# Four graph layers on one core: one logarithm per eight slots, the sort, the ranks and the sums spread over the engines in another way

## Chip, cores and metric

One Trainium2 chip, one of its cores. The metric is the device time of one launch in microseconds. Before the change the median of three runs is 1530.24 us (1530.18 to 1530.9).

## The reference

128 graphs of 128 nodes with 64 features pass through four layers. Each layer first applies a LayerNorm and a ReLU (`h`), and its result is added to `x`.

```python
h = jnp.maximum(_layernorm(x), 0.0)
# layer 0, Chebyshev:  z0 = h, z1 = A h, z_k = 2 A z_(k-1) - z_(k-2)
x = x + sum(z_k @ theta[k] for k in range(4))
# layer 1, degree-normalised:  row_sum = sum(A + I), d = row_sum ** -0.5 where row_sum > 0
x = x + relu(d[:, None] * ((A + I) @ (d[:, None] * (h @ W))))
# layer 2, attention:  cos = h h^T / (|h||h|^T + 1e-7)
x = x + softmax(beta * cos + mask(cos < 0) + 10 * A) @ h
# layer 3:  for each pair (i, j):  e = exp(-10 (A_ij - centre_k) ** 2), k < 150
#   w = ssp(ssp(e @ W1 + b1) @ W2 + b2),  ssp(v) = softplus(v) - log 2
x = x + h * sum_j w_ij
```

`A` is the adjacency. Most of its entries are zero, and the others lie between 0.05 and 0.158.

## The kernel before

Four graphs make a tile, so there are 32 tiles; the work on one is called a period here. Nodes stand on the 128 partitions. In the last layer `w` is the same for every zero entry, so the kernel keeps only what is not zero: VectorE sorts each row of the adjacency, eight values at a time (`sort_max`, `sort_remove`), into `TOP` = 56 slots. It counts the entries of each row (`counts`); TensorE compares the counts of all rows (`delta`), VectorE makes ranks and permutations of that (`ranks`, `perms`), and TensorE brings the rows into the order of their counts (`rank_parts`, `permT`). Long rows need many slots, short ones few; `BLOCKS` lists how many rows take part in which slots. This makes 9 units of 512 columns per tile.

A unit passes through a pipeline: `arg` (TensorE) forms the exponents of 32 radial functions, `rbf` (ScalarE) their exponential, `layer1` (TensorE) the first product, `exp1` and `log1` (ScalarE) its softplus, `layer2` (TensorE) the second product, `exp2` (ScalarE) its exponential, `tree` (VectorE, two steps) and `product` (GpSimd) multiply the values of four slots. One logarithm of the product (`log2`, ScalarE) then stands for four. `sum_slots` and `close_sums` add the logarithms, `sT_mm` and `sperm` bring them back into the order of the nodes, `combine` closes the tile.

The banks `ps_arg`, `ps_v1`, `ps_v2` between TensorE and ScalarE are single: `layer1` waits for `exp1` of the unit before, `layer2` for `exp2` of the unit before. The buffers `t2` between VectorE and GpSimd are double.

Beside the units run the other layers, as steps: those of layers 0 and 1 for the next tile (`adjT`, `hT_`, `cheb` of orders 3 to 0, `row_sums`, `degrees`, `hw`, `gcn_mm`), those of layer 2 for the present one (`h2T_mm`, `nT_mm`, `D_mm`, `dots`, `cosines`, `logits`, `row_max`, `shift`, `pT_mm`, `att_mm`), the sort for the tile after the next, the last sums for the tile before. `ps_a` belongs to layers 0 and 1, `ps_b` to layer 2, `ps_rank` to ranks and last sums.

Each engine executes in the order in which its instructions are written. The tables `PE_AT`, `ACT_AT`, `DVE_AT`, `POOL_AT` say in which of 36 slots of a period (four per unit) a step stands. The first four tiles and the last two are written out; the 26 between run in a hardware loop whose body holds two tiles (`periods`, `e.Fori`).

Of the kernel before, what the change touches and what calls it, by code (L numbers as in the profile page):

```python
# [54 lines left out]
QH = COLS // 4  # L55
LQ_PARTS = 3
# [71 lines left out]
def adjacency_layers(nc, x, adj, theta, wk, beta, w1, b1, w2, b2, c32, c16, out):  # L128
# [6 lines left out]
    with ExitStack() as ctx:  # L135
# [1398 lines left out]
```

## Time and profile before

| | |
|---|---|
| median of the runs | 1530.24 us |
| the profiled execution | 1529.8 us, span 1528.0 us |
| TensorE busy | 1428.0 us, 93% |
| VectorE busy | 1393.0 us, 91% |
| ScalarE busy | 1325.9 us, 87% |
| GpSimd busy | 738.5 us, 48% |
| TensorE's granted clock | 0.996 |

The page names an engine PE, DVE, ACT or POOL (TensorE, VectorE, ScalarE, GpSimd), and a line by its number in the kernel. An f32 product stands in the records as more than one MATMUL. Three engines are nearly full, so the shares alone do not tell which one the others wait for; the pace of a tile and each engine's gaps within it do.

### The profile page before, as it was taken

Reading aid. Unit: us, or ns where it says so; the run is one execution under the profiler, and the core shown is the slowest. Engines: PE = TensorE matmul, PEld = TensorE weight load, DVE = VectorE, ACT = ScalarE, POOL = GpSimd, SP = SyncE. Lnnn points to the kernel's source line nnn. Section 1 sums busy time; section 2 is a strip of 40 time slices with the busy share of each in tenths; the row PEclk is TensorE's granted clock in tenths of the full one; section 3 lists DMA queues with packets and bytes.
Section 4 is the critical chain, followed back from the end, with each engine's and each line's share of the span. In section 5 each row is a group of like instructions: output and inputs, shape, how many; then the busy total and the mean of one; then the engine's idle time right before and its main releaser. Section 6 shows DMA issues by size and latency. Waiting matters only on the chain.

```text
span 1528.0 us, 32587 instructions
## 1 busy us (share of the span) xinstructions
PE 1428.0 (93%) x9135; PEld 814.8 (53%) x9135; DVE 1393.0 (91%) x5655; ACT 1325.9 (87%) x1767; POOL 738.5 (48%) x1009
## 2 busy tenths in 40 slices
PE   3899999999999999999999999999999999999995
PEld 2555555555555555555555555555555555555542
DVE  7699999989999998999999999898999989999864
ACT  1499999989989899898989989899898989989995
POOL 1344555455455454555455455454555455445443
PEclk9999999999999999999999999999999999999998
DMA  1000000000000000000000000000000000000000
GB/s 48 11 18 22 5 22 18 22 22 21 11 14 17 21 21 21 10 14 18 21 21 21 11 14 17 21 21 21 7 17 18 21 21 21 11 15 17 11 12 15
DMA packets 61828, 27.30 MB, mean 18 GB/s; under 512 B 36880, under 2 KB 61456, under 8 KB 61712
## 3 DMA queue, kind: packets, MB, share of 16 engines
q1 hardware_dynamic: 61712, 26.20, 6.1%
q14 instruction: 97, 0.79, 0.2%
q8 instruction: 19, 0.31, 0.1%
HBM read 13.60 MB, written 12.58 MB: 17 GB/s over the span
## 4 chain that ended last, share of the span: by engine, by line
PE 51%; issue 17%; DVE 14%; ACT 12%; POOL 6%; DVEq 0%; ACTq 0%; POOLq 0%
PE ps_v L848 18%; PE ps_v L840 10%; PE ps_a L872 4%; PE ps_a L881 4%; ACT wbuf L627 4%; PE ps_arg L830 3%; DVE srt_w L1132 3%; ACT hbuf L622 3%; DVE srt L1125 3%; POOL prod L536 2%; POOL rstd L498 2%; ACT sbuf L617 2%; ACT lq L637 2%; DVE t L1322 1%; PE ps_b L974 1%
## 5 line engine op out<-in xcount | busy, mean ns | idle before, releaser
L848 PE MATMUL ps_v<-hbuf,w2bd 128*128 128x512 f32 x1152 | 553.1, 602 | 18.5 <-ACT wbuf L627 18.5
L536 POOL TENSOR_TENSOR prod<-t 128x256 f32<-128x256 f32 x288 | 215.1, 747 | 314.6 <-DVE t L1326 314.6
L617 ACT ACTIVATE sbuf<-ps_v,b1c 128x1024 f32<-128x1024 f32 x288 | 327.2, 1136 | 29.0 <-PE ps_v L840 28.9
L627 ACT ACTIVATE wbuf<-ps_v 128x1024 f32<-128x1024 f32 x288 | 302.5, 1050 | 37.7 <-PE ps_v L848 36.7
L840 PE MATMUL ps_v<-ebuf,w1z 64*128 64x512 f32 x1152 | 327.1, 644 | 6.1 <-ACT sbuf L617 4.4
L622 ACT ACTIVATE hbuf<-sbuf 128x1024 f32<-128x1024 f32 x288 | 313.9, 1090 | 0.8
L848 PEld LDWEIGHTS ps_v<-hbuf,w2bd 128*128 128x128 f32 x1152 | 196.4, 190 | 166.2 <-issue 164.6
L494 POOL TENSOR_TENSOR sq<-xc 128x256 f32<-128x256 f32 x128 | 86.6, 677 | 346.4 <-DVE xc L1210 346.4
L1326 DVE SCALAR_TENSOR_TENSOR t<-wbuf,einv,t 128x512 f32<-128x512 f32 x288 | 226.1, 785 | 0.2
L830 PEld LDWEIGHTS ps_arg<-ranked,c16s 128*128 128x128 f16 x1792 | 82.8, 98 | 216.8 <-issue 193.3
L613 ACT ACTIVATE ebuf<-ps_arg 128x512 f32<-128x512 f32 x288 | 180.2, 626 | 6.3 <-PE ps_arg L830 6.3
L840 PEld LDWEIGHTS ps_v<-ebuf,w1z 64*128 64x128 f32 x1152 | 87.6, 185 | 162.7 <-ACT ebuf L613 86.4
L1132 DVE MATCH_REPLACE8 srt_w<-srt,srt_w 128x128 f32<-128x128 f32 x640 | 168.8, 273 | 0.0
L1125 DVE MAX8 srt<-srt_w 128x8 f32<-128x128 f32 x768 | 166.5, 279 | 0.4
L1322 DVE TENSOR_SCALAR t<-wbuf,einv 128x512 f32<-128x512 f32 x288 | 140.1, 487 | 22.9 <-ACT wbuf L627 21.2
L498 POOL TENSOR_TENSOR rstd<-var,expo 128x4 f32<-128x4 f32 x128 | 140.3, 1103 | 18.3 <-DVE var L1217 18.2
L637 ACT ACTIVATE lq<-prod 128x768 f32<-128x768 f32 (+2 forms) x96 | 139.6, 1454 | 3.0 <-POOL prod L536 3.0
L830 PE MATMUL ps_arg<-ranked,c16s 128*128 128x128 f16 (+6 forms) x1792 | 126.6, 202 | 0.0
L872 PE MATMUL ps_a<-th,hT 128*128 128x128 f32 x512 | 106.3, 300 | 16.4 <-ACT b3x L651 15.1
L872 PEld LDWEIGHTS ps_a<-th,hT 128*128 128x128 f32 x512 | 81.4, 195 | 53.1 <-issue 26.8
L545 POOL TENSOR_TENSOR sT<-sT,lq 128x8 f32<-128x8 f32 (+5 forms) x224 | 87.1, 389 | 17.7 <-POOL sT L545 0.2
L1333 DVE TENSOR_REDUCE sT<-lq 128x256 f32<-128x1792 f32 x32 | 64.4, 2013 | 2.7 <-ACT lq L637 2.7
(179 smaller groups left out, 2393.5 us busy)
## 6 DMA issues: line engine op xcount, KB each, us to landing
adj_t<-in_adj SPq DMA_DIRECT2D x32, 256.0 KB, 2.9
x_t<-in_x SPq DMA_DIRECT2D x32, 128.0 KB, 2.8
x_h<-x SPq DMA_DIRECT2D x32, 128.0 KB, 1.7
x_h<-h SPq DMA_DIRECT2D x32, 128.0 KB, 1.7
out<-ofin SPq DMA_DIRECT2D x32, 128.0 KB, 2.0
c32s<-in_table SPq DMA_DIRECT2D x1, 387.0 KB, 5.0
c16s<-in_table SPq DMA_DIRECT2D x1, 384.0 KB, 4.5
thin<-in_L_gnn_theta SPq DMA_DIRECT2D x2, 64.0 KB, 2.4
```

The source lines that it names most:

```text
L536: pool.tensor_tensor(prods[:, :, 128 * u:128 * u + 128], n[:, :, 0, :], n[:, :, 1, :], ALU.mult).then_inc(prod_done, 1)
L613: act.activation(e_of(j), ps_arg[:, :], ACT.Exp).then_inc(e_done, 1)
L617: act.activation(sbuf1[q][:, :], ps_v1[:, :], ACT.Exp, bias=b1c[:, 0:1]).then_inc(s1_done, 1)
L622: act.activation(hbuf[q][:, :], sbuf1[q][:, :], ACT.Ln, bias=1.0).then_inc(h_done, 1)
L627: act.activation(wbuf[q][:, :], ps_v2[:, :], ACT.Exp).then_inc(w_done, 1)
L830: m = pe.matmul(ps_arg[:, 128 * i + c:128 * i + c + r], c16s[:, H_ARGW + 128 * j:H_ARGW + 128 * j + 128], ranked[p][:, n, 0:r], start=True ...
L840: m = pe.matmul(ps_v1[:, 512 * i:512 * i + 512], w1z[k, i, :], e_of(u)[k, :], start=True, stop=True)
L848: m = pe.matmul(ps_v2[:, r], w2bd[:, :], hbuf[q][:, r], start=True, stop=True)
L872: return pe.matmul(ps_a[:, 128 * h:128 * h + 128], hT[:, h, :], w, start=True, stop=stop)
L1125: m = dve.max(srt[:, g, 8 * r:8 * r + 8], (srt_w if r else adj_t[p])[:, g, :])
L1132: m = dve.match_replace(srt_w[:, g, :], srt[:, g, 8 * r:8 * r + 8], (srt_w if r else adj_t[p])[:, g, :], 0.0)
L1326: dve.scalar_tensor_tensor(out=b, in0=w[:, :, 0:2, :], scalar=einv[:, 0:1], in1=a, op0=ALU.add, op1=ALU.mult)\
```

## The change

- The products of two neighbouring units are multiplied once more on GpSimd (`fold_done`), so that one logarithm stands for eight slots. There are two logarithms per tile instead of three, over 636 columns per half instead of 1152. `sum_slots` on VectorE goes; `close_sums` on GpSimd adds all parts.
- `sort_remove` no longer finds and replaces eight values: it compares each entry with the smallest of the eight and multiplies by the outcome.
- The checks become elementwise running maxima (`top`, `most`) and a count of entries (`count_adj`, `count_sum`).
- `ranks` is one comparison over four graphs; TensorE sums it (`rank_mm`), and `perms` reads the ranks out of PSUM.
- `cheb2` has a 65th column of ones times one half, so that the row sums come out of the product; `row_sums` goes.
- LayerNorm adds epsilon on GpSimd (`eps4`), without the division by 64, and factors of 8 are put in elsewhere. In layer 1 the ReLU is applied to the transposed centred input, and the scale joins the degree factor (`degree_scale`, `dscale`).
- `h2` lies in `h2o` beside its ones; its transposes are four of 64 channels. `norm_rows` goes to GpSimd. The adjacency is loaded a second time (`load_again`) in place of the tenfold copy.
- The four tables of slots are written anew. The products of `layer2` are as they were.

```diff
-LQ_PARTS = 3
+QF = 512
+QE, QG, QEND = QF, QF + 120, QF + 124
+QH = QF + 128
+LQ_PARTS = 2
...
-PE_AT = {"adjT": 0, "delta": 5, "h2T_mm": 8, "hT0": 9, "cheb3": 10, "cheb2": 10, "rank_parts0": 11, "cheb1": 12,
+PE_AT = {"adjT": 0, "delta": 5, "rank_mm": 9, "hT0": 9, "cheb3": 13, "h2T_mm": 13, "cheb2": 14, "nT_mm": 15,
...
             def ln_power(ln, v, a, o):
+                pool.wait_ge(ln["var"], v)
+                pool.tensor_tensor(a[:, :], a[:, :], eps4[:, :], ALU.add).then_inc(ln["vareps"], 1)
...
+            def norm_rows(T, k, p):
+                pool.wait_ge(nT_done, T + 1)
+                pool.tensor_tensor(nTm[:, :, :], nT[:, :].unsqueeze(1).broadcast_to([G, G, 128]),
+                                   c32s[0:G, C_NMASK:C_NMASK + 512].rearrange("b (g m) -> b g m", g=G), ALU.mult)\
+                    .then_inc(nTm_done, 1)
...
             def product(t, u, q, prods):
...
+                if u % 2 == 0:
+                    pool.tensor_tensor(prods[:, :, j], a, b, ALU.mult).then_inc(prod_done, 1)
+                else:
+                    upto(pool, fold_done, 5 * t + u // 2)
+                    pool.tensor_tensor(odd[:, :, :], a, b, ALU.mult).then_inc(prod_done, 1)
+                    pool.wait_ge(prod_done, v)
+                    r = 128 if u < 7 else 112
+                    j = slice(128 * (u // 2), 128 * (u // 2) + r)
+                    pool.tensor_tensor(prods[:, :, j], prods[:, :, j], odd[:, :, 0:r], ALU.mult).then_inc(fold_done, 1)
+                if u == 8:
+                    pool.wait_ge(prod_done, v)
+                    for o, x, c, r in ((QE, odd, 112, 16), (QE + 80, prods, QE + 112, 8), (QG, prods, QG + 4, 4)):
+                        m = pool.tensor_tensor(prods[:, :, o:o + r], prods[:, :, o:o + r], x[:, :, c:c + r], ALU.mult)
+                    m.then_inc(fold_done, 1)
...
             def log2(T, k, p, i):
...
-                a, b = ((0, 3), (3, 7), (7, 9))[i]
-                act.wait_ge(prod_done, 9 * T + b)
-                upto(act, sred_done, T - 1)
+                a, b, n = ((0, 256, 2), (256, QEND, 5))[i]
+                act.wait_ge(fold_done, 5 * T + n)
                 upto(act, stail_step, TAIL * (T - 1))
...
-            def row_sums(T, k, p):
-                pe.wait_ge(x1_done, T + 1)
-                for g in range(G):
-                    m = pe.matmul(ps_a[:, g:g + 1], adj_tr[:, g, :], onesc[:, :], start=True, stop=True)
-                m.then_inc(rs_done, 1)
...
+            def rank_mm(T, k, p):
+
+                pe.wait_ge(later_done, T + 1)
+                for g in range(G):
+                    m = pe.matmul(ps_rank[:, g:g + 1], later[:, g, :], ones16[:, :], start=True, stop=True)
+                m.then_inc(rank_done, 1)
...
             def sort_remove(T, k, p, r):
                 dve.wait_ge(sort_step, SORT_STEPS * T + 2 * r + 1)
-                dve.memset(gate[:, :], 0.0)
                 for g in range(G):
-                    m = dve.match_replace(srt_w[:, g, :], srt[:, g, 8 * r:8 * r + 8], (srt_w if r else adj_t[p])[:, g, :], 0.0)
+                    v = (srt_w if r else adj_t[p])[:, g, :]
+                    m = dve.scalar_tensor_tensor(out=srt_w[:, g, :], in0=v, scalar=srt[:, g, 8 * r + 7:8 * r + 8], in1=v,
+                                                 op0=ALU.is_lt, op1=ALU.mult)
                 m.then_inc(sort_step, 1)
...
-            def sum_slots(T, k, p):
-
-                dve.wait_ge(lq_done, LQ_PARTS * (T + 1))
-                upto(dve, sT_pe, T)
-                dve.tensor_reduce(sT[:, :, :], lq[p][:, :, 0:7 * 128].rearrange("k h (r j) -> k h r j", j=7),
-                                  AX.X, ALU.add).then_inc(sred_done, 1)
```

TensorE before, from the h2 transposes (`ps_b<-c32s,h`) over `cheb3` and `cheb2` (`ps_a<-th,hT`, `ps_a<-b3x,adj_tr`), with `layer2` (`ps_v<-hbuf,w2bd`) and `layer1` (`ps_v<-ebuf,w1z`) between:

```order
L957 MATMUL ps_b<-c32s,h 128x128 x2
L866 MATMUL ps_a<-c32s,hcur 128x128 x2
L848 MATMUL ps_v<-hbuf,w2bd 128x512 x2
L872 MATMUL ps_a<-th,hT 128x128 x3
L881 MATMUL ps_a<-b3x,adj_tr 128x64 x2
L872 MATMUL ps_a<-th,hT 128x128
L881 MATMUL ps_a<-b3x,adj_tr 128x64 x2
L924 MATMUL ps_rank<-perm,parts 32x128 x16
L840 MATMUL ps_v<-ebuf,w1z 128x512 x2
```

The same place after the change:

```order
L913 MATMUL ps_a<-c32s,hcur 128x128 x2
L963 MATMUL ps_rank<-ones,later 128x1 x4
L894 MATMUL ps_v<-hbuf,w2bd 128x512 x2
L886 MATMUL ps_v<-ebuf,w1z 128x512 x2
L876 MATMUL ps_arg<-ranked,c16s 128x128 x4
L919 MATMUL ps_a<-th,hT 128x128 x2
L1007 MATMUL ps_b<-c32s,h2o 64x128 x4
L894 MATMUL ps_v<-hbuf,w2bd 128x512 x2
L919 MATMUL ps_a<-thz,hT 128x130
L929 MATMUL ps_a<-b3x,adj_tr 128x65 x2
L919 MATMUL ps_a<-thz,hT 128x130
L929 MATMUL ps_a<-b3x,adj_tr 128x65 x2
```

`cheb3` (the first two `th,hT` rows) and `cheb2` stood next to each other; now the h2 transposes and a `layer2` stand between them, and `rank_mm` (`ps_rank<-ones,later`) is new.

GpSimd before, around the products of two units (`prod<-t`) in the first half of a period:

```order
L528 TENSOR_TENSOR nrm<-n,half 128x4
L536 TENSOR_TENSOR prod<-t_0 128x2x128
L523 TENSOR_TENSOR h2o<-h,h2o 128x4x64
L509 TENSOR_TENSOR adj_0<-adj_t,ten 128x512
L536 TENSOR_TENSOR prod<-t_1 128x2x128
L494 TENSOR_TENSOR sq<-xc 128x256
L541 TENSOR_TENSOR sT<-sT,kmat 128x256
```

The same place after the change (`nTm` is what `D_mm` on TensorE waits for, the rows with `lq` and `sT` are `close_sums`):

```order
L560 TENSOR_TENSOR nrm<-n,half 128x4
L574 TENSOR_TENSOR odd<-t_0 128x256
L578 TENSOR_TENSOR prod<-prod,odd 128x2x128
L550 TENSOR_TENSOR nTm<-nT,c32s 4x512
L571 TENSOR_TENSOR prod<-t_1 128x2x128
L588 TENSOR_TENSOR lq<-lq 128x2x256
L591 TENSOR_TENSOR sT<-lq 128x256
L593 TENSOR_TENSOR sT<-sT,kmat 128x256
```

A unit's product is followed by its fold, and `norm_rows` stands behind both.

VectorE before, at the end of a period, across the turn of the loop (`nz<-srt` is the first row of `counts`):

```order
L1326 SCALAR_TENSOR_TENSOR t_0<-wbuf,einv,t_0 128x512
L1182 TENSOR_SCALAR junk,bad<-ps_rank,c32s,bad 128x4
L1259 SCALAR_TENSOR_TENSOR gcn<-ps_a,dinv 128x256
L1262 TENSOR_TENSOR x_0<-x,gcn 128x256
L1143 TENSOR_SCALAR nz<-srt 128x224
```

The same place after the change:

```order
L1296 SCALAR_TENSOR_TENSOR gcn<-ps_a,dinv 128x256
L1299 TENSOR_TENSOR x_0<-x,gcn 128x256
L1357 SCALAR_TENSOR_TENSOR t_0<-wbuf,einv,t_0 128x512
L1227 TENSOR_TENSOR most<-most,ps_rank 128x4
L1183 SCALAR_TENSOR_TENSOR srt_w<-srt_w,srt 128x128 x4
L1174 MEMSET gate 128x1
L1176 MAX srt<-srt_w 128x8 x4
L1261 SCALAR_TENSOR_TENSOR h_1<-xc,rstd 128x256
L1196 TENSOR_SCALAR nz<-srt 128x224
```

The last replacement and the last maximum of the sort, and h4, have moved in ahead of the period's end.

## Rows read from the trace of the kernel before

**Rows 1.** One tile's instructions, `shift`: duration least/median/most in ns, first and last start.

```profile
L1300 DVE TENSOR_TENSOR lsh<-logit,rmax x32: 684/692/695, 87.4 to 1496.2; 128x512 f32<-128x512 f32 x32
```

**Rows 2.** Busy time of each engine between two starts of `shift`.

```profile
core 0: us, PE busy (x) PEld busy (x) DVE busy (x) ACT busy (x) POOL busy (x), PEclk, DMA share, GB/s
132.26:177.27 45.01, 43.85 (x286) 25.05 (x285) 43.09 (x177) 41.30 (x56) 22.95 (x31) 1.00 0.07 19
726.04:770.66 44.62, 43.48 (x285) 24.85 (x284) 43.16 (x178) 40.90 (x55) 22.95 (x31) 1.00 0.06 18
770.66:817.69 47.03, 44.58 (x287) 25.25 (x286) 43.19 (x177) 41.74 (x58) 22.94 (x31) 1.00 0.06 17
862.32:953.96 91.64, 87.96 (x571) 50.10 (x570) 86.25 (x352) 82.56 (x111) 45.90 (x62) 1.00 0.06 18
```

**Rows 3.** TensorE in order of time: start, duration, tile, idle time before and its releaser.

```profile
705.64 0.44 PE L957 MATMUL ps_b<-c32s,h 128*128 128x128 f32 x2 [0.34 <-DVE h L1221]
...
708.94 0.38 PE L872 MATMUL ps_a<-th,hT 128*128 128x128 f32 x1 [0.47 <-ACT b3x L651]
...
741.32 0.70 PE L840 MATMUL ps_v<-ebuf,w1z 64*128 64x512 f32 x2 [0.23 <-ACT sbuf L617]
...
743.67 0.67 PE L848 MATMUL ps_v<-hbuf,w2bd 128*128 128x512 f32 x1 [0.44 <-ACT wbuf L627]
...
792.96 0.23 PE L912 MATMUL ps_rank<-c16s 128*128 128x128 f16 x1 [0.96 <-POOL diag L503]
```

**Rows 4.** TensorE in order of time: starts of steps and of what follows them.

```profile
712.05 0.44 PE L872 MATMUL ps_a<-th,hT 128*128 128x128 f32 x2
...
713.39 0.27 PE L963 MATMUL ps_b<-c32s,nrm 128*4 128x128 f32 x1
...
722.15 0.95 PE L887 MATMUL ps_a<-onesc,adj_tr 128*128 128x1 f32 x8
723.02 0.70 PE L840 MATMUL ps_v<-ebuf,w1z 64*128 64x512 f32 x2
...
750.68 0.39 PE L957 MATMUL ps_b<-c32s,h 128*128 128x128 f32 x2
750.90 0.38 PE L866 MATMUL ps_a<-c32s,hcur 128*128 128x128 f32 x2
...
793.64 1.94 PE L848 MATMUL ps_v<-hbuf,w2bd 128*128 128x512 f32 x4
```

**Rows 5.** VectorE at the turn of the loop: waits in total, and one in time.

```profile
DVE nz L1143 <- issue: 32.9, 12, 3.0
...
788.45 0.28 DVE L1143 TENSOR_SCALAR nz<-srt 128x224 f32<-128x224 f32 x1 [2.69 <-issue]
```

**Rows 6.** Groups of instructions: shapes, count, busy us, mean ns, idle before.

```profile
L1333 DVE TENSOR_REDUCE sT<-lq 128x256 f32<-128x1792 f32 x32 | 64.4, 2013 | 2.7 <-ACT lq L637 2.7
L637 ACT ACTIVATE lq<-prod 128x768 f32<-128x768 f32 (+2 forms) x96 | 139.6, 1454 | 3.0 <-POOL prod L536 3.0
L622 ACT ACTIVATE hbuf<-sbuf 128x1024 f32<-128x1024 f32 x288 | 313.9, 1090 | 0.8
L1132 DVE MATCH_REPLACE8 srt_w<-srt,srt_w 128x128 f32<-128x128 f32 x640 | 168.8, 273 | 0.0
L1221 DVE SCALAR_TENSOR_TENSOR hcur<-xc,rstd 128x256 f32<-128x256 f32 x64 | 26.8, 418 | 0.1
```

**Rows 7.** Groups of instructions of GpSimd.

```profile
L536 POOL TENSOR_TENSOR prod<-t 128x256 f32<-128x256 f32 x288 | 215.1, 747 | 314.6 <-DVE t L1326 314.6
L509 POOL TENSOR_TENSOR adj<-adj_t,ten 128x512 f32<-128x512 f32 x32 | 33.4, 1042 | 0.0
```

**Rows 8.** GpSimd and VectorE in order of time, and the group of the latter.

```profile
700.13 1.03 POOL L503 TENSOR_TENSOR diag<-c16s,cnt 128x512 f16<-128x512 f16 x1
700.17 1.54 DVE L1326 SCALAR_TENSOR_TENSOR t<-wbuf,einv,t 128x512 f32<-128x512 f32 x1
...
L1326 DVE SCALAR_TENSOR_TENSOR t<-wbuf,einv,t 128x512 f32<-128x512 f32 x288 | 226.1, 785 | 0.2
```

**Rows 9.** TensorE before the first tile, in order of time.

```profile
51.40 0.69 PE L866 MATMUL ps_a<-c32s,hcur 128*128 128x128 f32 x2 [1.59 <-DVE hcur L1221]
```

More of the change, by code:

```diff
@@ L75 @@
-DVE_AT = {"lnA1": 0, "counts": 0, "lnB1": 1, "ln_var_A1": 2, "max0": 3, "ln_var_B1": 3, "remove0": 4,
-    "check_sorted": 5, "ln_out_A1": 6, "ln_out_B1": 6, "ranks": 9, "norms": 9, "split_parts": 10, "perms": 10,
[5 rows of a table removed]
-POOL_AT = {"ln_square_A1": 0, "ln_square_B1": 0, "count_diag": 1, "ln_power_A1": 3, "ln_power_B1": 5,
-    "norm_square": 5, "norm_power": 9, "beside_ones": 12, "adj_times_10": 13, "ln_square_A2": 14, "close_sums": 16,
-    "degree_power": 19, "ln_power_A2": 19, "ln_square_B2": 24, "ln_power_B2": 28}
+PE_AT = {"adjT": 0, "delta": 5, "rank_mm": 9, "hT0": 9, "cheb3": 13, "h2T_mm": 13, "cheb2": 14, "nT_mm": 15,
+    "cheb1": 16, "D_mm": 16, "cheb0": 17, "rank_parts0": 17, "dots": 18, "rank_parts1": 20, "hT1": 23, "sT_mm": 25,
+    "pT_mm": 25, "hw": 25, "att_mm": 27, "sperm": 29, "permT": 31, "gcn_mm": 31}
@@ new lines @@
+ACT_AT = {"copy_adjT": 9, "copy_hT0": 12, "twice_b3": 17, "copy_h2T": 17, "twice_b2": 18, "copy_nT": 18, "log21": 19,
+    "log_D": 21, "recip_D": 21, "copy_ranked0": 21, "copy_ranked1": 26, "exp_logits": 27, "copy_hT1": 27,
+    "copy_pT": 28, "copy_sR": 29, "log20": 35, "copy_permT": 35}
+DVE_AT = {"counts": 0, "lnA1": 0, "lnB1": 0, "ln_var_A1": 2, "count_adj": 3, "ranks": 5, "ln_out_A1": 5,
+    "ln_var_B1": 8, "split_parts": 9, "ln_out_B1": 9, "max0": 10, "norms": 10, "remove0": 12, "max1": 13,
+    "remove1": 14, "perms": 16, "cheb_d1": 16, "max2": 17, "remove2": 18, "max3": 20, "cosines": 21, "cheb_x1": 21,
+    "degrees": 21, "logits": 22, "row_max": 23, "shift": 24, "remove3": 25, "ln_var_A2": 26, "max4": 26,
+    "remove4": 27, "attend": 29, "combine": 30, "max5": 30, "ln_var_B2": 30, "gcn_y": 30, "gcn_x2": 34, "remove5": 35,
+    "check_ranked": 35, "max6": 35, "ln_out_B2": 35}
@@ L87, in tables @@
+POOL_AT = {"ln_square_A1": 0, "count_diag": 0, "ln_square_B1": 0, "ln_power_A1": 1, "ln_power_B1": 4,
+    "norm_square": 5, "norm_power": 6, "norm_rows": 12, "close_sums": 15, "degree_power": 19, "ln_square_A2": 21,
+    "ln_power_A2": 22, "ln_square_B2": 24, "degree_scale": 24, "count_sum": 30, "ln_power_B2": 31}
 def tables():
@@ L185, in adjacency_layers @@
         adj_tr = sb("adj_tr", [128, G, N])
-        adj10 = [sb(f"adj10_{p}", [128, G, N]) for p in range(2)]
+        adj_c = [sb(f"adj_c{p}", [128, G, N]) for p in range(2)]
         ln_sum = sb("ln_sum", [128, G])
@@ L427, in _ @@
             load(*of(0, 1))
+            load_again(*of(0, 0))
             def period(k, p, nxt, nxt2):
@@ L554, in _ @@
             ln_power(lnA, 1, var, rstd)
-            adj_times_10(*t0)
+            count_sum(*t0)
+            degree_power(*t0)
             ln_square(lnA, 2, xc, sq)
-            degree_power(*t0)
             ln_power(lnA, 2, var, rstd)
+            degree_scale(*t0)
             def period(k, p, nxt, nxt2):
@@ L580, in steps @@
                         at("ln_power_A2", ln_power, lnA, 2 * t + 4, var, rstd)
+                        at("degree_scale", degree_scale, *n)
+                        at("count_sum", count_sum, *n)
                     if not first:
@@ L994, in _ @@
             delta(*t0)
+            pe.wait_ge(wz_done, WZ)
+            rank_mm(*t0)
             pe.wait_ge(consts_in, N_CONST)
@@ L1401, in _ @@
             sort_round(*of(0, 1), 5)
-            degree_inv(*t0)
-            ln_out(lnA, 2, xc, rstd, hcur[:, :, :])
             gcn_y(*t0)
```

314 lines of the change are left out of this document (159 added, 155 removed), and 5 rows, old and new, of the table DVE_AT.

## The prediction

> **What bounds the kernel now.** I read the page's busy times first: TensorE, VectorE and ScalarE are all near 90%, so shares do not say who sets the end. Then I took the pace from tile to tile, and then TensorE in order of time.
>
> The instruction that subtracts the row maximum (`shift`) runs once per tile: 32 times, from 87.4 to 1496.2 us [rows 1]. The windows run from one such start to the next: a tile in the part written out takes 45.01 us, in the loop 44.62 and 47.03 us in turn, 91.64 us per turn of two tiles [rows 2]. So a tile costs about 45.4 us on average, and only 87 us before the first and 32 us after the last are something else.
>
> In the short tile (44.62 us) TensorE is busy 43.48, VectorE 43.16, ScalarE 40.90, GpSimd 22.95 [rows 2]: two engines are nearly full. TensorE's own idle spots are few [rows 3]: 0.47 us for `twice_b3` (third Chebyshev product doubled and copied) every tile, 0.23 us for the first exponential's bank, 0.44 us for the second exponential; in a tile that follows the loop's turn also 0.34 us for h2 and 0.96 us for `diag` from GpSimd. From the h2 transposes at 705.64 to the next ones at 750.68 are 45.04 us [rows 3, 4]; without 0.47 + 0.23 + 0.44 these are 43.90 us of TensorE work. That is what a tile cannot go under as the work stands.
>
> The long tiles have another cause. At the turn of the loop VectorE stands still for 2.69 us ahead of `counts`, with no semaphore to blame; this happens 12 times, 32.9 us in all [rows 5]. VectorE has 1.5 us of air per tile, so it never makes that good: 47.03 - 44.62 = 2.41 us per turn come through to the pace, `diag` being late at 792.96 as one sign of it. TensorE and ScalarE show no such gap there.
>
> So the bound is TensorE's 43.90 us, plus what VectorE's fullness adds: about 1.1 us in every tile and 2.4 more at 12 turns.
>
> **The change, part by part, per tile.**
>
> *TensorE.* The row sums as four products of their own go: from 722.15 to 723.02 they hold the engine for 0.87 us [rows 4]. In their place stands a 65th column in `cheb2`, below 0.02 us. The h2 transposes become four of 64 channels instead of two of 128: the two took 0.22 us start to start (750.68 to 750.90), so +0.22 us. `rank_mm` is new: four f16 products with one column. The twelve f16 products of `delta` take 0.68 us (792.96 to 793.64) [rows 3, 4], so four take +0.23 us; bounds 0.1 and 0.35. Sum -0.42 us: 43.90 becomes 43.48 us. Layer two is the same two products per unit, at the same price.
>
> *TensorE's waits.* The orders show `cheb3` and `cheb2` next to each other before and layer two between them after, so the 0.47 us is covered if ScalarE reaches `twice_b3` within that step (the first exponential and the one of the distances precede it; I count the cover as just enough). The other short waits are for ScalarE, and there most is removed: three logarithms per tile, 1.454 us on average, 4.36 us in all (139.6 over 32) [rows 6], two of them writing with a stride. 1,272 elements per partition are left with unit stride; at 1090 ns per 1024 [rows 6] that is 1.35 us, at most two full ones or 2.18. So -3.0 us (-2.2 to -3.1), and ScalarE has 5 to 6 us of air instead of 3.7. I keep 0.2 us of waits per tile (0 to 1.0): 43.7 us.
>
> *VectorE.* `sum_slots` goes: 2.01 us. So does the second LayerNorm output of layer two, 0.42 us [rows 6] (its centred input is transposed directly, the scale joins the degree factor). `norm_rows` and `degree_inv` go to GpSimd, the additions of epsilon too, the two running maxima shrink, four row counts become one comparison. The sort's 24 replacements (273 ns each beside a load of values) become 24 compare-and-multiply with two inputs. No row shows one of 128x128: between the 273 ns of the replaced and the 418 ns of a 128x256 of the same kind [rows 6]. I take about 280 ns without the load, a gain near 1 us; the high end would be a loss of 2 us. Together VectorE loses about 5 us of work (2.4 us on the two certain rows alone, less the 2 us, up to 6). 43.2 becomes about 38 us.
>
> What that is worth is read at the turn: 5 us of air cover a 2.69 us standstill that had none. The sort of the next tile now ends in the last slot, so `counts` comes behind it; chain to check: last exponential, four replacements, one maximum, standstill, `counts`, `diag` on GpSimd, `delta` on TensorE. Between the tile's last layer two and `delta` TensorE has about one and a half units of the nine in a tile, at 44.62 / 9 = 5.0 us each some 7.5 us. I find the chain 0.2 to 0.5 us late there: 0.4 us is left of the 2.4, so 44.1 us in the tiles that follow a turn.
>
> *GpSimd.* Added: four folds of neighbouring units and three small ones, `norm_rows`, two wide additions in `close_sums`, four epsilon additions, `degree_scale`, `count_sum`; removed: the tenfold adjacency and the copy of h2 beside ones. The folds at 747 ns and `norm_rows` for the 1042 ns of `adj_times_10` [rows 7] make about +5 us: 23 becomes 28 of 44 us. It stays off the bound, unless its order hurts (below). The second load of the adjacency lies on SyncE's queue beside a DMA share of 0.06 [rows 2], ahead of nothing urgent: 0.
>
> One rule speaks against moving work this way. In the trace `tree`'s second step started at 700.17, just behind GpSimd's `diag` (700.13, 1.03 us), and took 1.54 us, where the mean of all 288 is 785 ns [rows 8]. The Trainium skill (SBUF — State Buffer, Who interferes with whom) says that a VectorE instruction with two SBUF inputs and a GpSimd instruction that reads SBUF exclude each other for a whole instruction. By that rule, the trace agrees, the 24 new two-input instructions are exposed where the old ones, with one input, were not. What it would cost is worked out as the first rival.
>
> *Start and end.* Before the first tile TensorE waits 1.59 us for hcur at 51.40 [rows 9], a wait that the direct transpose removes; with the row sums, the sort's cheaper rounds and two LayerNorm steps less I take -5 us (-2 to -8). In the tail `sum_slots` goes and folds, additions and a longer flag come: 0 (-1 to +3).
>
> **Sum**, against the profiled execution's own 1529.8 us. Twelve turns of two tiles: 91.64 - (43.7 + 44.1) = 3.84 us each, -46.1. Five tiles written out: 45.01 - 43.7 = 1.3 each, -6.5. The last two intervals, in which TensorE has less to do (no tile follows): -1.5 for both. Start -5, tail 0. Total -59.1, so 1470.7 us; the profiled execution lies 0.4 us under the median of the runs, so 1471.
>
> **Rivals.**
>
> *VectorE stays bound.* If each of the six groups of new two-input instructions meets one GpSimd instruction, that is 6 x 0.747 = 4.5 us, and the air is gone. Then a normal tile still gains TensorE's part (44.62 to 43.9), but the standstill comes through whole: 12 turns x 1.44 = 17, 5 x 1.1 + 5 at the start = 10, so 27 us gained: 1503. For: the meeting in rows 8, and GpSimd 5 us busier. Against: a mean of 785 ns leaves room for few such meetings today, though GpSimd is busy half the time. A half-way case, with the standstill half visible, is 1485 to 1495.
>
> *TensorE without any gap.* All waits vanish, 43.48 us everywhere: 12 x (0.22 + 0.62) + 5 x 0.22 = 11 us less, 1460. For: every other engine gets air. Against: single-buffered banks of layers one and two still hand over between ScalarE and TensorE.
>
> *Slower: TensorE waits for GpSimd's `norm_rows`.* `D_mm` now waits for a product that stands in GpSimd's queue behind `nrm`, an odd product and its fold, and waits itself for ScalarE's copy of the norms. TensorE cannot pass it: `rank_parts0`, `cheb0`, layer two stand behind. It has `cheb1` (712.05 to 713.39, 1.34 us) [rows 4] as cover. Late by copy 0.3, odd and fold 1.5, `norm_rows` 1.04, two exclusions 1.5, it comes 4.3 - 1.3 = 3 us late: 43.7 + 3 = 46.7 us per tile, 31 x 1.3 = 40 us above today's 45.4, less 5 at the start: 1565. It decides against the change from 1.9 us of new wait per tile (59.1 / 31). Against: by my reading the queue there is done about 1 us ahead of `cheb1`'s end.
>
> **How the numbers follow.** Forecast 0.72 (own range 1461 to 1484); no gap at all 0.06; VectorE bound or half-way 0.14; GpSimd's order costs something 0.08, of which 0.06 ends slower. Range 1452 to 1500. Below 0.2% (3 us) a run does not tell a change from none: faster 0.92, same 0.02, slower 0.06.
>
> **What would show it.** Right: the pace view with 43.5 to 44.3 us per tile and the two kinds of tile within 0.6 us; the standstill ahead of `nz` still about 2.7 us, TensorE busy over 97% between; VectorE near 38 us per tile; no wait of TensorE on GpSimd beyond `diag`. Wrong: tiles that still alternate by 2 us (VectorE not relieved), a row of TensorE waiting for `nTm`, a compare-and-multiply far above 300 ns, or ScalarE ahead of TensorE's layer two again.

## The result, and the profile after

The changed kernel takes 1579.86 us (median of four runs, 1578.61 to 1580.52) against 1530.21 us (four runs, 1530.15 to 1530.9): ratio 1.0322, 95% interval 1.0309 to 1.0335. It is slower by 3.2%; forecast was 1471 us, faster. The profiled execution has a span of 1576.8 us and a mean granted clock of 0.944.

The page after: busy time, share of the span, instructions of each engine.

```profile
span 1576.8 us, 31296 instructions
PE 1470.6 (93%) x9071; PEld 833.5 (53%) x9071; DVE 1402.1 (89%) x4066; ACT 1237.8 (78%) x1703; POOL 949.9 (60%) x1365
```

ScalarE has lost 88 us, as meant. TensorE is busy 43 us longer though it does less, and VectorE 9 us longer though `sum_slots` and more are gone. The two kinds of tile, between starts of `shift` (line 1331 now), which answer to [rows 2]:

```profile
749.83:797.01 47.18, 45.72 (x283) 26.05 (x282) 43.53 (x126) 37.98 (x54) 29.45 (x43) 0.93 0.08 22
797.01:845.08 48.07, 45.27 (x285) 24.88 (x284) 43.67 (x127) 39.30 (x55) 30.21 (x43) 0.96 0.08 23
```

Read the columns in turn: the tile takes 47.2 and 48.1 us (44.62 and 47.03 before); TensorE 45.7 and 45.3; VectorE 43.5 and 43.7, as full as before, where 38 were forecast; ScalarE 38 to 39; GpSimd 29 to 30 instead of 23. The granted clock is 0.93 and 0.96, where it was 1.00.

The two ends together are 4.4 us shorter: the first `shift` starts at 85.4 us (87.4 before) and behind the last one, at 1547.4, come 29.4 us (31.8 before). So the whole loss lies in the tiles.

Who waits on TensorE, in total, times and longest, and VectorE's largest wait of that kind, which answers to [rows 5]:

```profile
PE ps_rank L973 <- DVE perm L1245: 44.9, 29, 1.7
PE ps_rank L954 <- POOL diag L525: 16.8, 13, 10.8
DVE nz L1196 <- issue: 25.6, 12, 2.3
```

The first row is new: in 29 tiles TensorE waits for `perms`. It stands in time like this (start, duration, tile, idle before):

```profile
782.89 0.56 PE L929 MATMUL ps_a<-b2x,adj_tr 128*128 128x64 f32 x4
783.38 1.12 PE L1018 MATMUL ps_b<-nTm,nT 4*128 4x512 f32 x2
785.96 0.62 PE L973 MATMUL ps_rank<-perm,parts 128*32 128x128 f16 x16 [1.46 <-DVE perm L1245]
...
787.10 0.95 PE L929 MATMUL ps_a<-d,adj_tr 128*128 128x64 f32 x4
...
789.12 3.73 PE L894 MATMUL ps_v<-hbuf,w2bd 128*128 128x512 f32 x4
```

TensorE in stretches of one microsecond there (busy, granted clock, DMA share, GB/s):

```profile
785.00:786.00 1.00, 0.04 (x4) 0.98 0.00 0
786.00:787.00 1.00, 1.00 (x18) 0.50 0.00 0
791.00:792.00 1.00, 1.00 (x3) 0.50 0.00 0
792.00:793.00 1.00, 1.00 (x3) 0.60 0.00 0
793.00:794.00 1.00, 1.00 (x10) 1.00 0.00 0
```

Behind the norm product (`D_mm`, line 1018, whose operands fill four of 128 rows) and the gap, every product takes about twice its time: `cheb0`'s group of four 0.95 us instead of 0.56, four products of layer two 3.73 us instead of 1.94 [rows 4]. The clock is at 0.50 (1.2 instead of 2.4 GHz) for 6.8 us here. In the 29 tiles with this wait, of 1.27 to 1.71 us, it falls every time, for 6.8 us in 19 of them and for 3.4 us in ten: 164 us in all. At half the clock TensorE does half the work, so the wait is followed by a second cost of up to 82 us, 2.8 us per tile.

What VectorE and GpSimd do ahead of it:

```profile
778.12 1.13 DVE L1183 SCALAR_TENSOR_TENSOR srt_w<-adj_t,srt 128x128 f32<-128x128 f32 x4
...
780.85 2.15 DVE L1183 SCALAR_TENSOR_TENSOR srt_w<-srt_w,srt 128x128 f32<-128x128 f32 x4
781.14 1.44 POOL L550 TENSOR_TENSOR nTm<-nT,c32s 4x512 f32<-4x512 f32 x1 [0.49 <-ACT nT L726]
...
783.59 2.32 DVE L1245 TENSOR_SCALAR perm<-c16s,ps_rank 128x128 f16<-128x128 f16 x4
783.74 0.72 POOL L571 TENSOR_TENSOR prod<-t 128x256 f32<-128x256 f32 x1 [1.16 <-DVE t L1357]
784.42 1.26 POOL L588 TENSOR_TENSOR lq<-lq 128x512 f32<-128x512 f32 x1
```

Four compare-and-multiplies take 1.13 us in the first row, and 2.15 beside GpSimd's `norm_rows`. The four instructions of `perms` take 2.32 us beside a product and the first step of `close_sums`. The groups of such instructions over the whole run:

```profile
L1183 DVE SCALAR_TENSOR_TENSOR srt_w<-srt_w,srt 128x128 f32<-128x128 f32 x640 | 222.2, 405 | 0.4
L1245 DVE TENSOR_SCALAR perm<-c16s,ps_rank 128x128 f16<-128x128 f16 x128 | 71.9, 621 | 0.4 <-PE ps_rank L963 0.4
L1252 DVE SCALAR_TENSOR_TENSOR xc<-ln_sum,x_t 128x256 f32<-128x256 f32 x32 | 34.4, 1074 | 1.1
L1261 DVE SCALAR_TENSOR_TENSOR hcur<-xc,rstd 128x256 f32<-128x256 f32 x32 | 29.1, 909 | 0.0
```

`hcur` took 418 ns before [rows 6]; `perm` 255 and `xc<-ln_sum,x_t` 448.

### The profile page after: what moved, and what is told of

Read it like the earlier page. It is cut to its first block, busy times and chain, and to the rows that moved or that the text cites. A ratio compares the mean times of both kernels' runs of the same rounds, so it can differ in the third digit from the quotient of the medians.

```text
span 1576.8 us, 31296 instructions
## 1 busy us (share of the span) xinstructions
PE 1470.6 (93%) x9071; PEld 833.5 (53%) x9071; DVE 1402.1 (89%) x4066; ACT 1237.8 (78%) x1703; POOL 949.9 (60%) x1365
## 4 chain that ended last, share of the span: by engine, by line
DVE 42%; PE 36%; issue 16%; POOL 4%; DVEq 1%; ACT 1%; POOLq 0%; ACTq 0%
PE ps_v L894 15%; DVE srt_w L1183 7%; DVE t L1357 7%; DVE srt L1176 5%; PE ps_v L886 5%; DVE t L1353 5%; DVE perm L1245 4%; PE ps_a L919 3%; PE ps_a L929 3%; DVE ln_sum L1250 2%; PE ps_arg L876 2%; PE ps_b L1024 2%; POOL rstd L520 2%; DVE var L1257 2%; PE ps_b L1037 2%
## 5 line engine op out<-in xcount | busy, mean ns | idle before, releaser
L894 PE MATMUL ps_v<-hbuf,w2bd 128*128 128x512 f32 x1152 | 600.3, 647 | 1.4 <-ACT wbuf L678 1.4
L894 PEld LDWEIGHTS ps_v<-hbuf,w2bd 128*128 128x128 f32 x1152 | 211.1, 204 | 159.9 <-issue 156.5
L1183 DVE SCALAR_TENSOR_TENSOR srt_w<-srt_w,srt 128x128 f32<-128x128 f32 x640 | 222.2, 405 | 0.4
L571 POOL TENSOR_TENSOR prod<-t 128x256 f32<-128x256 f32 x160 | 121.7, 761 | 137.2 <-DVE t L1357 137.2
L1353 DVE TENSOR_SCALAR t<-wbuf,einv 128x512 f32<-128x512 f32 x288 | 155.2, 539 | 8.9 <-ACT wbuf L678 8.0
L518 POOL TENSOR_TENSOR var<-var,eps 128x4 f32<-128x4 f32 x128 | 57.0, 445 | 117.6 <-DVE var L1257 117.6
L574 POOL TENSOR_TENSOR odd<-t 128x256 f32<-128x256 f32 x128 | 96.1, 751 | 39.4 <-DVE t L1357 39.4
L578 POOL TENSOR_TENSOR prod<-prod,odd 128x256 f32<-128x256 f32 (+1 forms) x128 | 98.9, 773 | 10.0
L711 ACT CAST ranked<-ps_rank 128x512 f16<-128x512 f32 x64 | 37.4, 585 | 73.7 <-PE ps_rank L973 73.7
L919 PE MATMUL ps_a<-th,hT 128*128 128x128 f32 x384 | 93.8, 345 | 1.2 <-ACT b2x L705 0.5
```

The lines of the kernel that those rows point to most:

```text
L894: m = pe.matmul(ps_v2[:, r], w2bd[:, :], hbuf[q][:, r], start=True, stop=True)
L1183: m = dve.scalar_tensor_tensor(out=srt_w[:, g, :], in0=v, scalar=srt[:, g, 8 * r + 7:8 * r + 8], in1=v, op0=ALU.is_lt, op1=ALU.mult)
L1353: dve.tensor_scalar(a, w[:, :, 2:4, :], einv[:, 0:1], None, ALU.add).then_inc(t1_done, 1)
```

## The experiments

Each ran beside the kernel before on the same chip, e1 to e8 on one and e9 and e10 on another (1529.9 to 1530.2 us); ratios are to that, with a 95% interval. The theory with which they began: VectorE is late (no gain from the new sort step, GpSimd in its way), so TensorE waits for `perms`, and the wait pulls the clock down. The rival: the clock, or GpSimd alone, or the wait alone makes the loss.

**e1: `perms` earlier.** In `DVE_AT` of the changed kernel:

```diff
-    "remove1": 14, "perms": 16, "cheb_d1": 16,
+    "remove1": 14, "perms": 11, "cheb_d1": 16,
```

> The changed kernel with one number altered: perms on VectorE at slot 11 instead of 16, so that TensorE no longer stands in front of rank_parts0. Theory 1 (the wait for perms and the fall of TensorE's granted clock behind it cost about 1.6 + 3.4 us per tile): the wait and the fall go, 45 to 46 us per tile at most, time 1430 to 1500 us. Theory 2 (VectorE, busy 43.6 us per tile and held up by GpSimd, is the bound itself): the wait only moves to another VectorE product, time 1560 to 1585 us.

Measured: 1515.22 us, ratio 0.9905 (0.9889 to 0.9922), clock 0.995. One number in a table turns 3.2% slower into 1% faster. The time lies between the ranges of the two theories, and each has a part: the fall of the clock went, and the wait moved rather than went; the next one does not pull the clock down (TensorE's largest wait):

```profile
PE ps_b L1030 <- ACT pexp L740: 43.6, 29, 1.5
```

Its two kinds of tile:

```profile
765.41:811.71 46.30, 43.44 (x286) 24.36 (x284) 43.40 (x127) 39.00 (x53) 30.23 (x43) 1.00 0.08 23
811.71:856.42 44.71, 43.08 (x286) 24.31 (x284) 43.85 (x127) 38.42 (x53) 30.89 (x43) 1.00 0.08 24
```

The attention's exponentials come late because `shift` on VectorE does. In the tile of 44.71 us VectorE is busy 43.85: it now sets the pace.

**e2: the gap filled.** Ahead of `rank_parts0` seven products whose result nobody reads:

```diff
+                if j == 0 and not (isinstance(T, int) and T == 0):
+                    pe.wait_ge(w_done, 9 * (T - 1) + 4)
+                    for _ in range(7):
+                        pe.matmul(ps_v2[:, 0:512], id16, c16s[:, H_ID:H_ID + 512], start=True, stop=True)
                 pe.wait_ge(perm_done, T + 1)
```

> The changed kernel with seven f16 products of 512 columns on TensorE (about 1.5 us, written to a bank that layer two overwrites) in front of rank_parts0, in the place where TensorE stands idle for 1.45 to 1.71 us; VectorE and GpSimd unchanged. Theory 1a (the gap itself lets the granted clock fall): clock 1.00 there, the step behind 3.4 us shorter, 29 x 3.4 = about 100 us less: 1470 to 1500 us. Theory 1b (the clock falls for another reason, such as the load of the chip as a whole): the clock still falls, time 1575 to 1590 us.

Measured: 1514.71 us, 0.99 (0.9884 to 0.9917), clock 0.996. TensorE does more work and the kernel is 65 us faster, `perms` as late as it was. No fall is left in the tiles, as theory 1a had it, but its range began 15 us lower. This is the clock's share by itself: 65 us over 29 tiles are 2.2 us each; of the 2.8 us the rest is not regained, since VectorE bounds again. And e1, which takes the wait at this place away too, is no faster (1515.2 us): next to VectorE's fullness that wait as such cost nothing. A tile of this run:

```profile
721.01:765.59 44.58, 44.51 (x292) 24.91 (x292) 43.72 (x127) 38.45 (x54) 30.26 (x43) 1.00 0.09 24
```

**e3: the old replacement in the changed kernel.** `match_replace` and its `gate` again:

```diff
+                dve.memset(gate[:, :], 0.0)
                 for g in range(G):
-                    v = (srt_w if r else adj_t[p])[:, g, :]
-                    m = dve.scalar_tensor_tensor(out=srt_w[:, g, :], in0=v, scalar=srt[:, g, 8 * r + 7:8 * r + 8], in1=v,
-                                                 op0=ALU.is_lt, op1=ALU.mult)
+                    m = dve.match_replace(srt_w[:, g, :], srt[:, g, 8 * r:8 * r + 8], (srt_w if r else adj_t[p])[:, g, :], 0.0)
```

> The changed kernel with the sort's old replacement (match_replace, one input from SBUF, with its gate) in place of compare-and-multiply. If the new two-input form, held up by GpSimd, makes perms late: about 24 x 0.1 us less on VectorE per tile, perms earlier by 1 us or more, the gap in front of rank_parts0 shorter than the one that lets the clock fall, time 1480 to 1540 us. If the sort is not it, but perms itself (2.3 us for four): the gap stays above 1 us, time 1560 to 1580 us.

Measured: 1537.06 us, 1.006 (1.004 to 1.008), clock 0.961. The wait for `perms` halves to 0.75 us in all 29 tiles, and the clock falls in 19 of them, in some stretches of the run in every second one; 106 us at half the clock instead of 164. The group behind the gap takes 0.62 us where it falls, 0.41 where it stays up, behind the same product and the same gap:

```profile
767.14 0.62 PE L973 MATMUL ps_rank<-perm,parts 128*32 128x128 f16 x16 [0.76 <-DVE perm L1244]
...
815.67 0.41 PE L973 MATMUL ps_rank<-perm,parts 128*32 128x128 f16 x16 [0.75 <-DVE perm L1244]
```

So these two alone do not decide whether it falls in a given tile. The two tiles, clock 0.93 and 1.00:

```profile
731.98:778.01 46.03, 45.27 (x283) 25.88 (x281) 42.77 (x156) 37.71 (x53) 29.49 (x43) 0.93 0.08 23
778.01:824.13 46.12, 43.90 (x287) 24.65 (x285) 41.20 (x157) 39.47 (x55) 29.58 (x43) 1.00 0.08 23
```

**e4: such a gap in the kernel before.** Two slots moved there, so that `perms` comes late:

```diff
-    ... "ranks": 9, "norms": 9, "split_parts": 10, "perms": 10,
-    "sum_slots": 12, "negatives": 13, ...
+    ... "ranks": 9, "norms": 9, "split_parts": 10, "perms": 13,
+    "sum_slots": 14, "negatives": 13, ...
```

> The kernel before with two numbers altered: perms at slot 13 and sum_slots at slot 14 on VectorE, so that TensorE stands idle about 1.5 us in front of rank_parts0, with nothing else of the change. If such a gap at this place is enough to let the granted clock fall: clock 0.5 for about 7 us behind it, 4 to 5 us per tile, time 1640 to 1680 us. If it is not: the gap alone costs 1.5 us or less per tile, time 1535 to 1580 us.

Measured: 1631.76 us, 1.0665 (1.0647 to 1.0683), clock 0.981. There is no four-row product ahead of this gap. The clock falls behind all twelve gaps of 2.05 us and behind two of the three of 0.96 us in the tiles written out, never behind the other 14, of 1.01 to 1.12 us; each time for 3.4 us, half of what was expected, so the time stays 8 us under the expected range:

```profile
755.94 0.41 PE L924 MATMUL ps_rank<-perm,parts 128*32 128x128 f16 x16 [2.05 <-DVE perm L1203]
```

Stretches of two microseconds behind it (busy, clock):

```profile
756.00:758.00 2.00, 2.00 (x20) 0.61 0.00 0
758.00:760.00 2.00, 2.00 (x13) 0.53 0.00 0
```

The clock accounts for 24 us at most (14 falls of 3.4 us at half speed). The edit delayed other steps too (waits for `pexp` up to 1.1 us), so its 102 us are not the price of the gap alone.

**e5: e1 and e3 together.**

> The changed kernel with perms at slot 11 and the old one-input replacement in the sort, both. With perms at slot 11 alone a tile takes 44.7 and 46.6 us in turn, VectorE is busy 43.6 us of it and TensorE, which has 43.1 us of work, waits 1.5 us for the shifted logits. Theory 1 (VectorE is full, and the two-input form costs it about 1.5 us per tile more than the old one because GpSimd holds it up): VectorE falls to 42 us or less, the 1.5 us wait goes, 43.4 to 44.0 us per tile, time 1470 to 1495 us. Theory 2 (the two forms cost the same, 43.6 us is the rest of the work): 1510 to 1520 us.

Measured: 1463.46 us (1461.8 to 1463.62), 0.9561 (0.9544 to 0.9578), clock 0.996. It is the fastest version, 4.4% under the kernel before and 7 us under the range of theory 1:

```profile
694.92:737.53 42.61, 42.61 (x284) 24.28 (x283) 41.27 (x157) 38.17 (x53) 30.33 (x43) 1.00 0.09 25
737.53:782.86 45.33, 43.37 (x287) 24.42 (x285) 40.58 (x157) 39.02 (x55) 30.53 (x43) 1.00 0.08 24
```

In the short tile TensorE is busy for all of its 42.61 us. In the long one VectorE's standstill at the turn is still seen, as waits of 0.63 us for `diag` and 1.33 us for `hcur`. It comes in two pieces now, the second ahead of the first centred input; e3 has that piece too, e1 and the changed kernel have not, and why was not found:

```profile
DVE nz L1195 <- issue: 25.9, 12, 2.3
DVE xc L1251 <- issue: 14.6, 12, 1.4
```

**e6: only the compare-and-multiply, in the kernel before** (the reverse of e3's diff).

> The kernel before with compare-and-multiply in place of match_replace in the sort and nothing else (GpSimd busy 23 us per tile as before). If the form itself is no faster and is held up by GpSimd: VectorE busy up by 0.5 to 1.5 us per tile and the time with it, 1535 to 1580 us. If it is faster, as the prediction had it (1 us per tile): 1500 to 1528 us.

Measured: 1569.31 us, 1.0258 (1.024 to 1.0277), clock 0.995. This edit alone costs 39 us, though GpSimd has no more to do:

```profile
743.87:790.09 46.22, 43.99 (x287) 24.99 (x285) 45.22 (x147) 41.51 (x55) 23.85 (x31) 1.00 0.06 17
790.09:838.31 48.22, 44.54 (x289) 25.17 (x287) 44.77 (x147) 41.62 (x55) 24.25 (x31) 1.00 0.06 17
```

The group of the new instruction:

```profile
L1132 DVE SCALAR_TENSOR_TENSOR srt_w<-srt_w,srt 128x128 f32<-128x128 f32 x640 | 231.0, 419 | 1.4
```

VectorE has 45.2 and 44.8 us per tile instead of 43.2 [rows 2]: 1.8 us more. The mean is 419 ns beside 273 [rows 6]. The single records tell why. The 260 of these instructions with no GpSimd instruction beside them take 335 to 354 ns each, and so do most that share time with a GpSimd instruction. The exceptions are 146 that run beside parts of `close_sums` or beside a root and a product on GpSimd: 403 to 822 ns. What those take over 344 ns is 50 us, 1.6 of the 1.8 us per tile. In e5 no `match_replace` takes more than 285 ns, whatever GpSimd does.

**e7: shorter folds.** e1 with the four folds over 4 columns instead of up to 128; the odd units are left out of the sums, all but four columns of each.

```diff
                     j = slice(128 * (u // 2), 128 * (u // 2) + r)
-                    pool.tensor_tensor(prods[:, :, j], prods[:, :, j], odd[:, :, 0:r], ALU.mult).then_inc(fold_done, 1)
+                    j = slice(128 * (u // 2), 128 * (u // 2) + 4)
+                    pool.tensor_tensor(prods[:, :, j], prods[:, :, j], odd[:, :, 0:4], ALU.mult).then_inc(fold_done, 1)
```

> The changed kernel with perms at slot 11, and the four folds per tile on GpSimd over 4 columns instead of 128 (the products of the odd units are left out of the sums, so part of the result is missing); every semaphore and every other instruction as it is. It takes about 4 x 0.5 us of work off GpSimd and nothing off VectorE. If GpSimd's work holds VectorE up (rows of VectorE with two inputs from SBUF, or in its faster mode, wait while GpSimd reads): VectorE's busy time falls by 0.7 to 2 us per tile though its work is the same, time 1480 to 1505 us. If it does not: VectorE 43.6 us and 1510 to 1520 us.

Measured: 1490.54 us, 0.9743 (0.9726 to 0.976), clock 0.994. GpSimd loses 1.9 us of work per tile (mean over four tiles 30.73 in e1, 28.87 here), VectorE, whose instructions are the same, 0.8 us (43.67 to 42.88), and the run 25 us, 0.8 per tile. So here about 0.4 us of VectorE's time went with each us of GpSimd's work.

**e8: the norm product three times.** e1 with `D_mm` repeated into the same bank:

```diff
+                for _ in range(2):
+                    pe.matmul(ps_b[:, :], nT[:, :], nTm[:, :, :].rearrange("b g m -> b (g m)"), start=True, stop=True)
                 pe.matmul(ps_b[:, :], nT[:, :], nTm[:, :, :].rearrange("b g m -> b (g m)"), start=True, stop=True)\
```

> The changed kernel with perms at slot 11 and the product of the norms (4 rows of the array used, 1.05 us) done three times over, with no gap on TensorE in front of rank_parts0. It tells what lets the granted clock fall. If a busy TensorE keeps its clock whatever its products are: clock 0.99 or more, 2.1 us of work more per tile, at most 1585 us. If a product that uses 4 of 128 rows counts as little activity: the clock falls to 0.5 behind it, mean clock 0.93 to 0.97, time 1600 to 1700 us.

Measured: 1597.13 us, 1.0443 (1.0424 to 1.0462), clock 0.94. Two more products cost 82 us over e1, 2.6 us per tile, of which 2.1 were expected for the work alone. The clock is as low as the second theory had it, the time 3 us under its range. There is no gap at all here, and the clock falls all the same: from 794 to 796 us it is 0.50, and four products of layer two take 3.34 us instead of 1.94. It falls so in all 32 tiles, where with one such product and no gap (e1) it fell in one of 32.

```profile
790.77 1.98 PE L1019 MATMUL ps_b<-nTm,nT 4*128 4x512 f32 x4
792.59 1.41 PE L1020 MATMUL ps_b<-nTm,nT 4*128 4x512 f32 x2
793.93 0.62 PE L973 MATMUL ps_rank<-perm,parts 128*32 128x128 f16 x16
...
797.09 3.34 PE L894 MATMUL ps_v<-hbuf,w2bd 128*128 128x512 f32 x4
```

**e9: the norm product on all rows.** The changed kernel, `perms` in slot 16 as it was, with `nT` and `nTm` on 128 partitions, the last 124 zero:

```diff
-        nT = sb("nT", [G, 128])
-        nTm = sb("nTm", [G, G, 128])
+        nT = sb("nT", [128, 128])
+        nTm = sb("nTm", [128, G, 128])
...
+            pool.memset(nT[:, :], 0.0).then_inc(wz_done, 1)
+            pool.memset(nTm[:, :, :], 0.0).then_inc(wz_done, 1)
...
```

> The changed kernel with the norm product (D_mm) over all 128 rows of the array: its two operands have 128 partitions, of which the last 124 are zero. Its column count and the wait of about 1.5 us for perms behind it stay. Theory A, that the granted clock falls because few rows are at work in the product and none in the wait behind it: no more 0.50 behind the wait, mean clock above 0.99, the tile loses about 3.4 us until VectorE's 43.6 us with its waits bounds it, as with the filled wait: 1515 to 1530 us. Theory B, that the wait alone makes the clock fall (or that rows of zeros count as none): 0.50 for about 6 us behind it as in the changed kernel, mean clock 0.944, 1580 us.

Measured: 1539.45 us, 1.0053 (1.0038 to 1.0069), clock 0.973: between the two theories. The clock falls in 16 of the 29 tiles with the wait, where it fell in all 29 of the changed kernel, and is at half for 72 us instead of 164.

```profile
763.16 1.08 PE L1021 MATMUL ps_b<-nTm,nT 128*128 128x512 f32 x2
765.83 0.41 PE L976 MATMUL ps_rank<-perm,parts 128*32 128x128 f16 x16 [1.59 <-DVE perm L1248]
...
767.55 1.94 PE L897 MATMUL ps_v<-hbuf,w2bd 128*128 128x512 f32 x4
...
812.14 0.41 PE L976 MATMUL ps_rank<-perm,parts 128*32 128x128 f16 x16 [1.84 <-DVE perm L1248]
...
814.84 2.62 PE L897 MATMUL ps_v<-hbuf,w2bd 128*128 128x512 f32 x4
...
1044.36 0.41 PE L976 MATMUL ps_rank<-perm,parts 128*32 128x128 f16 x16 [1.60 <-DVE perm L1248]
...
1045.13 0.95 PE L932 MATMUL ps_a<-d,adj_tr 128*128 128x64 f32 x4
```

Behind 1.59 us of gap the products now run at full speed, where a gap of 1.46 us behind the four-row product halved the clock. The longer gaps are followed by a fall more often: 12 of 14 of 1.81 to 1.85 us, 2 of 5 of 1.67 and 1.68, 2 of 10 of 1.57 to 1.60; the last two rows show one of these two. So the four rows count, and the gap counts, together, but as in e3 a gap of one and the same length is followed by a fall in one tile and not in another, and what else decides was not measured. The run is 40 us faster than the changed kernel by operands full of zeros; half of the 92 us that the clock stays up longer are 46.

**e10: one step later in e5.** An attempt to shorten the wait for `hcur`:

```diff
-    ..., "ln_var_A1": 2, "count_adj": 3, "ranks": 5, ...
+    ..., "ln_var_A1": 2, "count_adj": 7, "ranks": 5, ...
```

> The best version so far (perms early, old replacement, 1463.5 us) with the count of the adjacency (count_adj, 0.67 us of VectorE) in slot 7 instead of 3, so behind hcur, for which TensorE waits 1.33 us behind each turn of the loop. Theory A, that this wait sets the long tile: it shrinks to about 0.65 us, 12 turns times 0.7 are 8 us, 1455 us. Theory B, that VectorE is as late at the next step that TensorE needs (it stood still for 2.3 and 1.35 us, and has to make that up anyway): hcur earlier, another wait longer, 1461 to 1464 us.

Measured: 1501.3 us, 0.9815 (0.9801 to 0.9828), clock 0.994: 38 us slower than e5, which neither theory had. The work is the same, the tiles take 46.4 and 44.1 us. Both together, and the mean of each engine:

```profile
sum 90.51, PE 86.76 PEld 48.67 DVE 84.31 ACT 77.38 POOL 60.59; mean PE 43.38 PEld 24.34 DVE 42.16 ACT 38.69 POOL 30.30
```

New waits, of VectorE and of TensorE:

```profile
DVE hcur L1260 <- POOL rstd L520: 17.4, 30, 0.6
PE ps_b L1030 <- ACT pexp L740: 23.1, 29, 0.8
```

In slot 3 `count_adj` had covered the time that GpSimd needs for `hcur`'s reciprocal root; now VectorE waits 0.58 us for it in 30 tiles. And the first step of `tree` takes 650 ns on average over its 288 instances instead of 512, which is 1.2 us per tile: it now meets GpSimd's instructions more often. VectorE's mean busy time goes from 40.9 to 42.2 us. The single records bear that out: 29 of these steps now run beside `norm_rows` and take 1325 ns, where in e5 those beside it took 469; 30 run beside `close_sums`, 1270 ns instead of 772; the others take what they took. That is 40 us together, the size of the whole loss; the wait adds up to 17 us, and no run separates the two.

## Why the prediction was wrong, point by point

- **TensorE's floor, 43.48 us: right in sign, too high.** Where nothing stands in its way (e5) it is 42.61. The 43.90 from which it was worked out came from a window between two h2 transposes that lies across both kinds of tile; the busy time of the short tile, 43.48 [rows 2], was the number to start from. From there the change takes 0.9 us, 0.4 forecast. Which of the three terms is off was not measured.
- **`twice_b3` covered:** right. No wait for it stands among TensorE's largest, where it was 0.47 us per tile [rows 3].
- **ScalarE, -3.0 us:** right within its bounds. 41.33 on average before, 38.74 after: -2.6.
- **VectorE, 43.2 to 38 us: this is the step that failed.** It measured 43.63. The compare-and-multiply, priced at 280 ns and a gain of 1 us, costs 1.8 us in the kernel before (e6) and 2.8 in the changed one (e1's 43.7 against e5's 40.9, both means of the two kinds of tile). Its price undisturbed was well read: four take 1.13 us. But four old ones take 1.13 us too, with their loads: those lie beside the replacement before them, so there was no gain to have, and nearly the whole cost is what the two-input form suffers beside GpSimd (e6). With the gain that did not come that is 3.8 us of the 5.6 us by which the term missed. The other 1.8 us are covered by instructions that now run beside a GpSimd product, fold or `diag`, and take their old time in the few tiles where they do not: from the kernel before to e5 `hcur` goes from 418 to 908 ns, `xc<-ln_sum,x_t` 448 to 815, `lsh` 692 to 1079, `nz` 269 to 537, `ofin` 426 to 663, `rsp` 150 to 638: 2.2 us together. Beyond VectorE's own sum it was this lateness that made TensorE wait for `perms`.
- **The rule on the shared port** was used for a rival with 14% where it was the main case. The Trainium skill (SBUF — State Buffer, Who interferes with whom) lets a VectorE instruction with two SBUF inputs and a reading GpSimd instruction exclude each other for a whole instruction, and names the one-input scalar form in its fast mode beside it. The trace agrees on both: 2.15 us for 1.13, and `perm` 2.32 us for four that take 0.74 elsewhere. The prediction counted meetings of the six new groups alone, at 4.5 us, and forgot the one-input forms.
- **GpSimd, 28 us:** 29.7, about right; some of it is blocked time too, as in e6, where GpSimd's busy time grew from 22.95 to 24.05 us without new work. `norm_rows`, priced by the 1042 ns of `adj_times_10`, took 1.44 us.
- **Hidden standstill at the turn:** it is 2.3 us at most now, and was to be hidden by 5 us of air, of which there were none. Even in e5, with 1.3 us of air in the short tile, a turn still costs about 2.4 us (44.9 to 45.3 against 42.6), where 0.4 was forecast.
- **TensorE's waits, 0.2 us:** the second step that failed. They are 1.5 us for `perms` alone, in 29 tiles. `perms` (slot 16) stands right behind two rounds of sorting (slots 12 to 14), and the prediction looked at `norm_rows` only as what could hold TensorE there. It foresaw the place (`D_mm`, `rank_parts0`), not the partner.
- **The clock** was nowhere in the sum, so put at nothing without a reason; it is the larger part of the miss. Filling the gap (e2) gave 65 us back with the work of every other engine left as it was. Without the fall the changed kernel would have been 1% faster than the kernel before, as e2 is.
- **Start and tail, -5 and 0:** measured -2.0 and -2.4; the sum, -4.4, is right by luck.
- **The slower rival** (1565 us, 6%) had a fitting time for another reason: TensorE never waits for `nTm` in the loop's tiles.

Together: 1579.9 less 64.6 for wait and clock (e1) is 1515.2; less 51.8 for the sort's form (e5) is 1463.5, 8 us below the forecast. So the forecast was about the time of a kernel that differs from the changed one in one slot and one instruction, and that is luck in part: for two tiles it had 43.7 + 44.1 us, e5 has 42.6 + 45.0, a floor forecast too high against a turn forecast too cheap, and VectorE has 40.9 us there, not 38.

## What to carry to other kernels

A VectorE instruction is priced with its neighbours on GpSimd: where an instruction with two SBUF inputs takes the place of one with one input, or work goes to GpSimd from an engine that is full, add the blocked time (here 0.8 us of VectorE for 1.9 us of GpSimd), and expect the gain to depend on slots (e10: 38 us for one move). On a TensorE that is nearly always busy, look at every new wait for what stands just ahead of it: behind a product on few rows a gap of 1.5 us cost up to another 2.8 us per tile in clock, 2.2 of them regained by filling it. When a change of many parts comes out slow, first try its order: here one table entry was worth 4%.

## What the runs showed of the hardware

- The granted clock falls from 1.00 to 0.50 without any long standstill of TensorE, and how often depends on the product ahead and on the gap behind it. Falls counted over the tiles of each run:

| ahead of the gap | gap, us | falls |
|---|---|---|
| product on four rows, 1.12 us (changed kernel) | 1.27 to 1.71 | 29 of 29 |
| the same (e3) | 0.75 to 0.77 | 19 of 29 |
| the same (e1) | none | 1 of 32 |
| the same, gap filled (e2) | none | 0 of 32 |
| three such products (e8) | none | 32 of 32 |
| the same product on 128 rows, 124 of them zero (e9) | 1.57 to 1.85 | 16 of 29 |
| other products on 128 rows (e4) | 2.04 to 2.06 | 12 of 12 |
| the same (e4) | 0.95 to 1.12 | 2 of 17 |
| other products on 128 rows, another place (e1) | 0.81 to 1.54 | 0 of 29 |

- The Trainium skill (TensorE: Matmul & The Clock Gate, Part 1: The HAM clock gate) says that a monitor of how busy TensorE has been sets this clock. By busy time alone e8, with TensorE busy for the whole of the stretch shown, would have kept it; e8 and e9 were made from e1 and the changed kernel by altering the four-row product alone. How the monitor counts, and why it falls in one tile and not in another behind the same product and gap, was not measured.
- `match_replace` with its load and the compare-and-multiply are the same undisturbed, 1.13 us for four of 128x128 f32; only the latter grows beside GpSimd, and only beside some of its instructions (e6: 146 of 768).
